# The first modulation's scale folded into the projection weights, its shift added as a bias after projection, and part of the following work placed ahead of attention

### Which function is being tuned?

```python
mod = (silu(c) @ wmod).reshape(8, 6, 1, 1024)
sa, ca, ga, sb, cb, gb = (mod[:, i] for i in range(6))
h = layernorm(x) * (1 + ca) + sa          # first modulation: scale ca, shift sa
q = h @ wq;  k_lat = h @ wk_down;  v_lat = h @ wv_down
k = k_lat @ wk_up;  v = v_lat @ wv_up     # 8 heads, 2 kv heads, latent size 32
x = x + ga * (causal_attention(q, k, v) @ wo)
h = layernorm(x) * (1 + cb) + sb
x = x + gb * (shared(h) + routed_top2(h)) # 8 experts
```

### What does the change do?

The first vector formed is now ca, and the scale (1 + ca) goes into the weights: `wq_aug` is written with a scale per partition, k's and v's weights are multiplied by it. Unscaled copies (`wq_raw`, `wkv_raw`, `wv_in`) stay, and TensorE multiplies them with sa ("bs", 40 products of one column and 8 of 64): the shift becomes a bias of each projected column, added where the projections are copied out of PSUM. The copies of `hT` are plain. The copies of chunk 0's projections ("ev") now follow the bias. The statistics of chunk 1, `wo`'s loads and six of the eight sums of the third vector stand ahead of attention, four sums of the fourth move from attention over chunk 1 to that over chunk 0, and GpSimd normalises two of chunk 0's four tiles, which ScalarE did before.

```diff
-MCOL = (0, 1, 2, 4, 3, 5)
+MCOL = (1, 0, 2, 4, 3, 5)
...
+    s = sums(0, 0, 8) + [("wup", 0)] + t(0) + t(1) + [("st", 0), ("mc", 0), ("kv", 0)]
+    s += f(0) + t(2) + f(1) + [("st", 1)] + t(3) + f(2) + [("st", 2)] + t(4) + f(3) + t(5) + f(4)
+    s += [("st", 3), ("rs", 0)] + [("n1", i) for i in range(4)] + sums(1, 0, 1) + t(6) + f(5) + sums(1, 1, 2)
+    s += t(7) + f(6) + sums(1, 2, 3) + prep_turn(0) + f(7) + pj(4) + pj(0) + pj(1) + sums(1, 3, 8)
+    s += [("st", 4), ("st", 5), ("mc", 1)] + pj(2) + [("st", 6), ("st", 7), ("rs", 1)]
+    s += [("n1", i) for i in range(4, 8)] + [("lwo", h) for h in range(8)]
+    s += [("bs", 0)] + pj(3) + [("bs", 1)] + pj(5)
+    s += [("ev", 0, 4), ("k2", 0), ("ev", 0, 0), ("ev", 0, 1), ("kn", 0), ("ev", 0, 2), ("ev", 0, 3), ("q2", 0)]
+    s += [("ev", 0, 5), ("qn", 0)] + sums(2, 0, 2) + prep_turn(1) + sums(2, 2, 6) + prep_project(1)[:5]
...
-    s += prep_rows(0) + [("ma", 1, k) for k in range(8)] + [("mc", 1)]
-    s += prep_turn(0) + weave(prep_project(0), prep_rows(1))
-    s += prep_turn(1) + prep_project(1)[:5]
-    f = weave(weave(prep_project(1)[5:], sums[2]), prep_rows(2))
-    f = with_weights(f, [("lwo", h) for h in range(8)] + loads((15, 16, 17), UPP))
-    s += merge_early(attention(0), f, 11, with_weights(rows[2] + fold, loads((16, 17), LOW)))
+    f = weave(prep_project(1)[5:], sums[2][6:] + prep_rows(2))
+    f = with_weights(f, loads((15, 16, 17), UPP))
+    s += merge_early(attention(0), f, 11, with_weights(rows[2] + fold + sums[3][:4], loads((16, 17), LOW)))
-    f = weave(weave(prep_turn(2) + prep_project(2), sums[3] + rows[3]), prep_rows(3))
+    f = weave(weave(prep_turn(2) + prep_project(2), sums[3][4:] + rows[3]), prep_rows(3))
...
+                        for r in range(5):
+                            for dc in range(NDC):
+                                w = wkv_raw[:, dc, :] if r == 4 else wq_raw[dc // 4][:, dc % 4, r, :]
+                                t = pe.matmul(ps[b][:, r:r + 1], w, sa_bf[:, dc:dc + 1], start=(dc == 0), stop=(dc == NDC - 1))
...
-                    vec.tensor_scalar(hT_at(dc, 512 * c, 512), psb[XB[("tr", c, q)]][:, 512:1024], ca_col[:, dc:dc + 1],
-                                      sa_col[:, dc:dc + 1], ALU.mult, ALU.add).then_inc(v_hT, 1)
+                    vec.tensor_copy(hT_at(dc, 512 * c, 512), psb[XB[("tr", c, q)]][:, 512:1024]).then_inc(v_hT, 1)
...
-                        t = vec.tensor_copy(q_slot(c, r), bank)
+                        if c == 0:
+                            vec.wait_ge(v_bias, 1)
+                        t = vec.tensor_scalar_add(q_slot(c, r), bank, qk_bias[:, r:r + 1])
```

More of the change, by code:

```diff
@@ L240, in routed_tile, with start_of_core, t, f @@
     return s
+def start_of_core():
+    def t(dc):
+        return [("wqt", dc)]
+    def f(dc):
+        return [("wqf", dc)]
+    def sums(m, a, b):
+        return [("ma", m, k) for k in range(a, b)]
+    def pj(r):
+        return [("pj", 0, r, k) for k in range(4)]
+    s = sums(0, 0, 8) + [("wup", 0)] + t(0) + t(1) + [("st", 0), ("mc", 0), ("kv", 0)]
[7 more added lines that the diff above has]
+    s += [("ev", 0, 5), ("qn", 0)] + sums(2, 0, 2) + prep_turn(1) + sums(2, 2, 6) + prep_project(1)[:5]
+    return s
 def schedule():
@@ L246, in schedule @@
     s += [("ml", 3)] + [("lx", i) for i in range(12, 16)] + [("ml", 4), ("ml", 5)]
[L247 to L252, removed]
-    s += prep_rows(0) + [("ma", 1, k) for k in range(8)] + [("mc", 1)]
+    s += start_of_core()
     sums = [[("ma", m, k) for k in range(8)] for m in range(6)]
@@ L311, in banks @@
                 phase, n = new, 0
-        if x[0] in ("wup", "wqt", "wqf", "mc", "mr", "wo", "tr", "kn", "qn", "out", "xr", "rt") or (x[0] == "pj" and x[3] == 0):
+        if x[0] in ("wup", "wqt", "wqf", "mc", "mr", "wo", "tr", "kn", "qn", "out", "xr", "rt", "bs") or (x[0] == "pj" and x[3] == 0):
             at[x] = rings[phase][n % len(rings[phase])]
@@ L410, in build_program @@
         k2 = high("k2", [128, 512], BF16, 3, 2688)
+        v_bias_row = high("v_bias_row", [128, 64], F32, 3, 3712)
+        qk_bias = high("qk_bias", [128, 5], F32, 3, 3968)
+        sa_bf = high("sa_bf", [128, 8], BF16, 3, 4000)
         wq_aug = [high("wq_aug%d" % h, [128, 4, 4, 128], BF16, 4 + h) for h in range(2)]
@@ L415, in build_program @@
         z_sb = [high("z_sb%d" % k, [128, T], BF16, 7 + k) for k in range(2)]
+        wq_raw = [high("wq_raw%d" % k, [128, 4, 4, 128], BF16, 7 + k) for k in range(2)]
         wkv_bf = high("wkv_bf", [128, NDC, 128], BF16, 9)
@@ L422, in build_program @@
         c_si32 = high("c_si32", [128, 8], F32, 9, 3968)
-        sa_col = high("sa_col", [128, 8], F32, 9, 4000)
         ca_col = high("ca_col", [128, 8], F32, 9, 4032)
@@ L434, in build_program @@
         wk_in = high("wk_in", [128, NDC, 64], BF16, 16)
+        wv_in = high("wv_in", [128, NDC, 64], BF16, 16, 1024)
+        wkv_raw = high("wkv_raw", [128, NDC, 128], BF16, 15, 2048)
+        sa_wide = high("sa_wide", [128, NDC, 128], BF16, 12)
         wku_s = high("wku_s", [32, 2, 128], F32, 15)
@@ L536, in build_program @@
         v_st, v_hT, v_proj = sem("v_st"), sem("v_hT"), sem("v_proj")
+        v_raw, v_kvs, v_bias, p_bias, a_sa = sem("v_raw"), sem("v_kvs"), sem("v_bias"), sem("p_bias"), sem("a_sa")
         v_k2, v_knm, v_q2, v_kvb = sem("v_k2"), sem("v_knm"), sem("v_q2"), sem("v_kvb")
@@ L563, in n1_done @@
         def n1_done(i):
-            return (a_n1, i + 1) if i < 4 else (g_n1, i - 3)
+            return (a_n1, i + 1) if i < 2 else (g_n1, i - 1)
         def hT_at(dc, lo, w):
@@ L681, in _ @@
                 gpsimd.dma_start(out=wk_in[:], in_=dwkd.ap().rearrange("(p k) n -> p k n", k=8)).then_inc(d_kd, 16)
-                gpsimd.dma_start(out=wv_bf[:], in_=dwvd.ap().rearrange("(p k) n -> p k n", k=8)).then_inc(d_kv, 16)
+                gpsimd.dma_start(out=wv_in[:], in_=dwvd.ap().rearrange("(p k) n -> p k n", k=8)).then_inc(d_kv, 16)
                 gpsimd.dma_start(out=wg_bf[:].rearrange("p (h u) n -> p h u n", h=2), in_=dwg.ap().rearrange("(h p u) n -> p h u n", h=2, u=4)).then_inc(d_kv, 16)
@@ L709, in normalise1 @@
                 def normalise1(i):
-                    if i < 4:
+                    if i < 2:
                         return
                     gpsimd.wait_ge(g_rs1, 2 * (i // 4) + 2)
-                    gpsimd.wait_ge(p_tr, 4 * (i // 4))
+                    if i >= 4:
+                        gpsimd.wait_ge(p_tr, 4 * (i // 4))
                     gpsimd.tensor_scalar(nb[:, i % 4, :], xr[:, i % NXR, 0:D], st_l[:, i, 2:3], st_l[:, i, 3:4],
@@ L763, in weights @@
                         gpsimd.wait_ge(v_row, 8)
[L764 to L767, removed]
+                    elif k in (15, 16):
+                        gpsimd.wait_ge(v_bias, 2)
                     elif k == 17:
@@ L920, in norm_transpose @@
                 def norm_transpose(c, q):
-                    for i in (4 * c, 4 * c + 3):
+                    for i in (4 * c + 1, 4 * c + 3):
                         pe.wait_ge(*n1_done(i))
@@ L939, in project @@
                             pe.wait_ge(a_wq, 8)
-                            pe.wait_ge(d_kv, 32)
-                            pe.wait_ge(v_kvb, 1)
+                            pe.wait_ge(v_kvs, 1)
                         pe.wait_ge(a_hT, 4 * c + 4)
@@ L955, in project, with shift_bias @@
                         freed[b] = PROJ_DONE[(c, r)]
+                def shift_bias(half):
+                    b = XB[("bs", half)]
+                    claim(b)
+                    if half == 0:
+                        pe.wait_ge(v_mod, 2)
+                        pe.wait_ge(v_raw, 8)
+                        pe.wait_ge(v_kvb, 1)
+                        for r in range(5):
+                            for dc in range(NDC):
+                                w = wkv_raw[:, dc, :] if r == 4 else wq_raw[dc // 4][:, dc % 4, r, :]
+                                t = pe.matmul(ps[b][:, r:r + 1], w, sa_bf[:, dc:dc + 1], start=(dc == 0), stop=(dc == NDC - 1))
+                    else:
+                        pe.wait_ge(a_sa, 1)
+                        pe.wait_ge(d_kv, 32)
+                        for dc in range(NDC):
+                            t = pe.matmul(ps[b][:, 64:128], sa_wide[:, dc, :], wv_in[:, dc, :], start=(dc == 0),
+                                          stop=(dc == NDC - 1))
+                    freed[b] = (v_bias, half + 1)
+                    t.then_inc(p_bias, 1)
                 def k_norm(c):
@@ L1190, in _ @@
                         project(n, item[2], item[3])
+                    elif kind == "bs":
+                        shift_bias(n)
                     elif kind == "kn":
@@ L1263, in mod_columns, with raw_fold, scale_kv, shift_bias @@
                     if m:
+                        vec.tensor_copy(sa_bf[:], ps[b][:, 0:8]).then_inc(v_mod, 1)
+                    else:
                         vec.tensor_scalar_add(ca_col[:], ps[b][:, 0:8], 1.0).then_inc(v_mod, 1)
```

(78 more changed lines are left out.)

### What does the profiler show before the change?

The page is one execution under the profiler, slowest core; times in us unless marked ns, Lnnn a source line. Parts: engine busy times, 40 slices in busy tenths (PEclk is TensorE's granted clock), DMA queues, the critical chain, the costliest instruction groups (busy, mean ns, idle before and its releaser), DMA issues.

```text
span 749.6 us, 14540 instructions; the slowest of 8 cores (737.2 to 749.6 us)
## 1 busy us (share of the span) xinstructions
PE 581.1 (78%) x4067; PEld 275.8 (37%) x4067; DVE 383.6 (51%) x589; ACT 319.2 (43%) x428; POOL 268.9 (36%) x254
## 2 busy tenths in 40 slices
PE   0427675876887777776859999599888999999991
PEld 0425332321322222222335555255444455555440
DVE  4555388775446867775755665233323333333341
ACT  0162352765776567766314443133322333333330
POOL 3000525070000203214100043236666676766654
PEclk9967696996898789978979999799999999999997
DMA  8999659999930868879998796969999988887886
GB/s 211 241 305 340 114 141 207 242 250 206 227 132 13 186 180 229 252 216 263 198 195 223 207 255 165 224 163 142 155 134 154 151 133 130 134 132 122 131 123 85
DMA packets 51784, 137.04 MB, mean 183 GB/s; under 512 B 7008, under 2 KB 7488, under 8 KB 51712
## 3 DMA queue, kind: packets, MB, share of 16 engines
q0 software_dynamic: 27360, 62.42, 54.4%
q1 hardware_dynamic: 23040, 73.41, 29.9%
q10 hardware_dynamic: 1312, 0.28, 0.2%
HBM read 128.47 MB, written 39.32 MB: 224 GB/s over the span
## 4 chain that ended last, share of the span: by engine, by line
PE 30%; DMA 30%; issue 15%; DVE 11%; ACT 7%; POOL 3%; SPq 1%; ACTq 1%; DVEq 0%; POOLq 0%
DMA y<-yb,idx_s 21%; PE sp L1099 5%; ACT pT L1693 4%; PE sp L993 4%; PE ps L1017 3%; DMA wm<-wmod 3%; PE ps L1099 3%; PE sp L1103 3%; DVE acc L1250 2%; POOL y L817 2%; PE ps L948 2%; DMA identb<-c_identb 2%; DMA xg<-h_rows,idx_g 2%; DMA h_rows<-h2o 1%; SPq L593 1%
## 5 line engine op out<-in xcount | busy, mean ns | idle before, releaser
L1693 ACT ACTIVATE pT<-sp 128x1024 bf16<-128x1024 f32 (+3 forms) x160 | 133.8, 894 | 75.6 <-PE sp L1000 45.0
L1103 PE MATMUL sp<-w_q,xT 128*128 x624 | 149.6, 383 | 6.1 <-issue 4.4
L817 POOL DMA_INDIRECT y<-yb,idx_s x78 | 123.0, 1577 | 71.8 <-DMA y<-yb,idx_s 47.3
L1528 DVE TENSOR_TENSOR act_s<-sp,silu_s 128x512 bf16<-128x512 f32 x55 | 38.0, 692 | 159.4 <-PE sp L1103 136.7
L1726 ACT COPY xT<-ps 128x1024 bf16<-128x1024 bf16 x55 | 55.6, 1010 | 95.0 <-PE ps L1092 94.9
L1740 ACT ACTIVATE silu_s<-sp 128x512 bf16<-128x512 f32 x55 | 32.8, 597 | 142.3 <-PE sp L1103 104.9
L1103 PEld LDWEIGHTS sp<-w_q,xT 128*128 128x128 bf16 x624 | 59.6, 98 | 75.4 <-issue 23.1
L993 PE MATMUL sp<-q_aug,k_aug 64*128 64x512 bf16 (+3 forms) x320 | 57.7, 398 | 27.0 <-ACT pT L1693 26.1
L707 POOL TENSOR_TENSOR st_mv<-st_mv,lane_c 128x1 f32<-128x1 f32 x16 | 8.9, 556 | 188.9 <-DVE st_mv L1380 188.9
L1547 DVE SCALAR_TENSOR_TENSOR yb<-ps,w_slot,gbv 128x512 f32<-128x512 f32 x78 | 58.6, 751 | 34.7 <-PE ps L1103 27.9
L1103 PE MATMUL ps<-w_q,actT 128*128 x312 | 73.7, 379 | 1.1 <-ACT actT L1732 1.1
(11 more groups left out here) (208 smaller groups left out, 798.8 us busy)
## 6 DMA issues: line engine op xcount, KB each, us to landing
wm<-wmod SPq DMA_DIRECT2D x48, 512.0 KB, 16.1
xr<-x SPq DMA_DIRECT2D x16, 512.0 KB, 19.4
xw<-x SPq DMA_DIRECT2D x16, 512.0 KB, 9.0
y<-xw SPq DMA_DIRECT2D x16, 512.0 KB, 7.3
w_q<-w_up POOLq DMA_DIRECT2D x14, 512.0 KB, 14.5
w_q<-w_down POOLq DMA_DIRECT2D x14, 512.0 KB, 15.9
w_q<-w_gate POOLq DMA_DIRECT2D x14, 512.0 KB, 12.5
yb<-y SPq DMA_DIRECT2D x12, 512.0 KB, 6.8
```

Of the source, the lines that this page charges most:

```text
L817: gpsimd.indirect_dma_start(dy_half[:, :], bass.IndirectOffsetOnAxis(ap=idx_s[:, dch, r:r + 1], axis=0), yb[:, r % 3, cols], None, compute ...
L1103: m = pe.matmul(dst, lhsT, w_q[k // 4][:, bass.ds(o, HE)], start=start, stop=stop)
L1528: vec.tensor_tensor(act_s[:], ps[1][:, :], silu_s[:], ALU.mult).then_inc(v_act, 1)
L1693: act.activation(pT[:, u % 4, :, 0:w], sp[u % 2][:, :, 0:w], ACT.Exp).then_inc(a_exp, 1)
```

### What were the times without the change?

| | before |
|---|---|
| time, median of 3 runs | 749.41 us (748.78 to 749.98) |
| profiled execution | 751.17 us, span of the slowest core 749.6 us |
| cores | 737.2 to 749.6 us |
| PE, DVE, ACT, POOL busy | 78%, 51%, 43%, 36% of the span |
| chain that ended last | PE 30%, DMA 30%, issue 15%, DVE 11%, ACT 7% |

### What did the forecast say?

The second modulation vector was taken to bound the front, VectorE attention over chunk 0. Gains of 3.5 us at attention's start, 2.6 in chunk 0 and 1.7 in chunk 1, about 8 us, gave 741.5 us, range 735 to 748.5.

### What happened to the run time?

Change in run time: -1.3%.

| | before | after |
|---|---|---|
| time, median of 5 runs | 749.98 us | 740.67 us |
| ratio | | 0.9873 (95%: 0.9843 to 0.9903) |
| span of the slowest core, profiled | 749.6 us | 739.1 us |
| PE, DVE, ACT, POOL busy | 78%, 51%, 43%, 36% | 77%, 53%, 43%, 36% |

What follows compares the result with a forecast made beforehand.

Steps and rivals of the forecast that it cites:

- the three terms of the sum: Forecast gains: 3.5 us at the start of attention, 2.6 in chunk 0, 1.7 in chunk 1, about 8 us.
- Chunk 0 loses 2.6 us net of what bounds it: Attention over chunk 0, bounded by VectorE: six sums (7.8 us) leave, four (5.2 us) come in; 2.6 us gain.
- 1 to 6 us at the start of attention, 3.5 as the likeliest: Ahead of attention: transposes and three projections run during the second vector's sums, so attention starts 1 to 6 us earlier.
- The reason given beforehand, projections ahead of the column sums: Ahead of attention: three projections, 1.9 us each at full clock or 3.4 at half, may delay column sums and bias.
- Of the 5.2 that chunk 1 loses, a third, 1.7: Attention over chunk 1: four sums, 5.2 us, leave; VectorE isn't the only limit, so 1.7 us counts as gain.
- Idle time in front of attention takes the six sums: Ahead of attention: six sums, 7.8 us, fall into VectorE's idle 7.46 and 4.56 us.
- the earlier start that it was credited with: Start of attention: earlier by 1 to 6 us, as only the shift's small products, copies, squares and bound follow 62.5 us.
- Later stages should pass it on: Stages behind attention follow its end and should pass on the gain of about 8 us.
- The foreseen loss, sums that wait for `wmod` beside `wo`'s loads: Ahead of attention: moved sums wait for loads; with attention some 5 us later, about 753 us; chance of slower 0.09.

### Why the prediction came out right, and where its steps were wrong

The prediction gave 741.5 us, the measurement 740.67. The direction and the size were right, but of the three terms of the sum two were too large and one much too small, and they made up for each other: that the number came so close is luck.

**The main cause.** The kernel became 1.27% faster because attention over chunk 0, where VectorE sets the pace (busy 18.94 of 20 us before), fell from 44.7 to 38.4 us (medians of the eight cores), 6.3 of the 10.0 us by which attention ends earlier. In its stretches 3.1 us come from one instruction: VectorE's square of chunk 1's q took 4.33 us while GpSimd normalised the third chunk, and 1.23 us once it ran ahead of that. Some 2.3 are the sums moved off VectorE, net of those moved in, and some 0.9 TensorE's clock. It is the sums' move that frees the square, as two fewer stand between the statistics that GpSimd waits for and the square: with the sums moved alone the kernel before had it at 1.23 us, and with the sums put back the kernel after had it at 2.11. With one wait that keeps GpSimd's normalisation behind the square, and nothing else changed, the kernel before took 42.4 us for chunk 0 and ended attention 4.0 us earlier. With the sums put back, the kernel after took 40.8 us for chunk 0, 0.9 of the added 2.4 in the square, and ended attention 3.3 us later. The clock was not tried by itself; over chunk 0 it was 0.81 in the kernel before and 0.85 in the kernel after (medians of the cores). The length of chunk 0 differs between cores of one kernel too: with that one wait added it was 42.4 to 42.5 us on seven cores at a clock of 0.80 and 39.7 on one at 0.87, where VectorE was also 1.2 us further in its list when attention started.

**"Chunk 0 loses 2.6 us net of what bounds it": the step that failed.** That VectorE bounds chunk 0 was right. The term counted only instructions that move, six sums out for 7.8 us and four in for 5.2. It measured 6.3 us in place of 2.6, and 3.1 of the gap is the square. The time of an instruction that the change does not touch was taken as fixed, although in the trace of the kernel before its row of 4.33 us stands beside one of 1.23 for the same shape in chunk 0:

```profile
78.69 1.23 DVE L1347 TENSOR_TENSOR q<-q_aug 128x2048 bf16<-128x2048 bf16 x1 [0.17 <-DVE q_aug L1327]
```

The sums themselves came out smaller, 5.8 us out and 3.5 in, but their difference of 2.3 near the 2.6. The stretches that they left lost 6.7 us, and some 0.9 of that is TensorE's clock: it waited 1.95 us for the last sum before, ran the third vector's row products (its sums over the partitions) at half speed and took 3.75 us for them, after it took 1.95 at full speed, and VectorE waits for the first half of that. On the one core of the kernel before that ran them at full clock, that stretch took 2.85 us in place of 3.79.

**"1 to 6 us at the start of attention, 3.5 as the likeliest": the size was off.** It was 1.5 us, within the spread of the cores. What follows the shift shrank, from 22.7 to 16.9 us (from the copy of the second vector's column sums to the end of the bound's exponent), 5.8 us. But that copy came 4.0 us later, at 66.3 in place of 62.3. The larger part, 2.9 us, is the last sum, which ended at 60.9 instead of 58.0, because VectorE now copies the transposed rows and `wq_raw` between the sums. The reason given beforehand, projections ahead of the column sums, made some 1.0: the column sums started 1.25 us behind the last sum in the median of the cores (0.9 to 2.4), before 0.25. The three projections took 7.0 us in the median, between the 5.7 us (3 times 1.9) expected at full clock and the 10.2 (3 times 3.4) at half. The eight products behind the column sums took 3.13 us on the slowest core, at a clock of 0.57. Nor is the shrinking the fold's alone. Chunk 1's statistics stood ahead of attention before as well, but between the copies of the projections, three groups of 1.61 us on the chain of the slowest core; after, all four groups are done before the bias is. What that brought was not tried by itself.

**"Of the 5.2 that chunk 1 loses, a third, 1.7": too large, and the reason stays open.** Chunk 1 went from 55.9 to 55.6 us. VectorE had slack there (busy 65% of it before). But TensorE's clock fell as well: it was 0.80 over chunk 1 on six cores of the kernel after, which took 55.3 to 55.6 us, and 0.85 and 0.84 on the two others, which took 53.2 and 54.2; before it was 0.84 to 0.88.

**"Idle time in front of attention takes the six sums": right, but only together with the fold.** With everything but the fold and the new order of the front, attention started as early (94.2 us), but the third vector's last sum ended 4.5 us after its start, with the fold 1.7 us; chunk 0 then took 41.5 us in place of 38.4. The fold's worth is thus not the earlier start that it was credited with. With its new order, VectorE passes chunk 1's copies earlier (on the slowest cores it begins the four sums behind them 6.4 us ahead of attention's start, without it 3.9), which makes room for the sums: 3.1 us of chunk 0, and 5.1 by the end of attention. Up to 1.3 of the 3.1 goes with TensorE's clock, as two cores without the fold that kept it at 1.00 took 40.2 us; why it fell on the six others was not tried.

**"Later stages should pass it on": right.** Attention ended 10.0 us earlier, the time is 7.3 to 11.8 us shorter. Chunk 2 gave another 1.9 us, which no term of the sum held. It is shorter in the kernels with the fold (70.3 to 71.0 us) than in those without (72.1 to 72.2); whether the cheaper copies of the rows do it (0.42 us instead of 0.54 on VectorE, 0.59 instead of 0.79 on ScalarE) or the clock was not tried, and stays open. The foreseen loss, sums that wait for `wmod` beside `wo`'s loads, did not come: the sums in front show no wait for a load.

### What carries over to other kernels?

Before summing what a change moves, look for rows of one shape with two durations: an instruction that takes 4.33 us here and 1.23 there is being held up, and a new order, even of other work, can free it or hold up another. Where VectorE bounds a stage, see which GpSimd work runs beside it, and keep that behind the VectorE operation that others wait for. Work moved into an idle stretch is worth what ends before that stretch does; what makes room there (here the fold and the order that it allows) may count for as much as the move. Compare the cores of one kernel as well: where the same work takes 42.4 us on one and 39.7 on another, look at TensorE's clock and at how far VectorE was when the stage started, before a difference between kernels is put down to the edit.

### What did the runs show of the hardware?

VectorE and GpSimd held each other up. A square of 128x2048 (bf16, both inputs in SBUF) took 1.23 us alone, 2.11 us where one GpSimd normalisation (1.19 us) had begun 0.15 us ahead of it, and 4.33 us where a normalisation had begun 0.11 us ahead, with an issue of a load and a second normalisation behind it. With the third vector's last two sums moved behind the third chunk's statistics, the square took 1.21 us and it was GpSimd's normalisations that were longer, three of them 5.72 us together where one alone takes 1.19. The Trainium skill, SBUF — State Buffer, section "Who interferes with whom", says that a VectorE instruction with two SBUF inputs contends with a GpSimd instruction that reads SBUF, and that the one issued first has the shared ports for its whole length while the other is blocked. The 2.11 us are near it: a square that starts at the end of the normalisation would take 2.27 in all (110.71 - 109.67 + 1.23). The 4.33 us go beyond it: by that rule the square would have started when the first normalisation ended at 112.59 us and taken 2.3 us in all (112.59 - 111.51 + 1.23), but it ran on past the end of the second one, at 114.36. The measurement decides; what kept it back in the 0.58 us between the two, when GpSimd issued a load of `wo`, the trace doesn't show.

The granted clock moves a whole stage. Attention over chunk 3 has the same work in the kernel after and in the one with those two sums moved, and took 79.9 and 84.6 us (medians of the cores). Windows of core 0, where it took 79.8 and 85.0 us, in the kernel after (stretch, length, busy PE, PEld, DVE, ACT, POOL; clock, DMA share, GB/s):

```profile
270.00:280.00 10.00, 7.68 (x84) 3.04 (x86) 7.19 (x15) 7.52 (x10) 2.90 (x4) 1.00 0.99 274
...
300.00:310.00 10.00, 6.28 (x60) 2.29 (x60) 7.62 (x13) 7.74 (x10) 2.30 (x3) 1.00 0.68 174
```

and in the one with the two sums moved:

```profile
270.00:280.00 10.00, 9.16 (x77) 2.94 (x78) 7.23 (x11) 6.31 (x9) 2.28 (x3) 0.71 1.00 259
...
300.00:310.00 10.00, 6.58 (x52) 2.13 (x50) 6.75 (x11) 6.76 (x9) 1.30 (x3) 0.66 0.76 184
```

The clock is 1.00 in one and 0.71 and 0.66 in the other, and TensorE gets fewer matmuls done (77 instead of 84, 52 instead of 60). Why it fell there was not tried. The two kernels differ by 1.8 us in chunk 0, by -1.5 in chunk 1 and by some 5 us in time (740.67 and 745.44), most of which lies in chunk 3, where nothing was edited; a verdict on such a kernel is safer by stages than by the time alone.
